# Moving the layer-0 products, the halving and the GpSimd joins to other banks of a two-layer interaction network kernel on eight cores

## The edit

All moves are in constants. In every stage the products of the next layer 0 go from banks 0, 2, 4, 6 to 3, 5, 6, 8, `hi` from 3, 5, 8, 12 to 5, 7, 8, 11, `lo` from 8, 10, 12, 14 to 10, 12, 13, 15, and TensorE's tiles from 12, 14, 16, 18 to 14, 16, 18, 20. What follows them moves by one or two banks. The first stage had all of this two banks late; that shift is gone, so its places change less. `halve` goes from bank 18 to bank 15, and both parts of `finish` follow the GpSimd addition 1, where they followed additions 3 and 4. The last stage keeps its own places.

```diff
@@ -71,16 +71,15 @@
 OWNER_LAST = "AAADADAD" "ADADADAD" "AAADDAAD" "ADAADADD"
 
 
-PE_TILE, PE_16, PE_Z1, PE_ECOL = (12, 14, 16, 18), 21, 12, 29
-ACT_HI, ACT_16, ACT_ECOL, ACT_C0, ACT_KEEP, ACT_Z1 = (3, 5, 8, 12), 10, 31, 21, 25, 30
-DVE_PROD, DVE_P16, DVE_LO, DVE_LO16 = (0, 2, 4, 6), 7, (8, 10, 12, 14), 16
-DVE_HALVE, DVE_C0, DVE_Z0 = 18, 23, 28
+PE_TILE, PE_16, PE_Z1, PE_ECOL = (14, 16, 18, 20), 22, 12, 30
+ACT_HI, ACT_16, ACT_ECOL, ACT_C0, ACT_KEEP, ACT_Z1 = (5, 7, 8, 11), 12, 31, 23, 27, 30
+DVE_PROD, DVE_P16, DVE_LO, DVE_LO16 = (3, 5, 6, 8), 9, (10, 12, 13, 15), 16
+DVE_HALVE, DVE_C0, DVE_Z0 = 15, 24, 29
 DMA_ADDS = (0, 1, 2, 3, 6)
 POOL_GATHER = (0, 1, 2, 3)
-POOL_FINISH, LAST_POOL_FINISH = (3, 4), (2, 3)
+POOL_FINISH, LAST_POOL_FINISH = (1, 1), (2, 3)
 
 POOL_LO = [(0, 2), (0, 2)] + [()] * LAST
-FIRST_LATE = 2
 
 LAST_HALVE, LAST_Z1, LAST_ZT, LAST_TURN, LAST_KEEP = 7, 22, 23, 26, 29
 LAST_FINISH = (18, 24, 30)
...
@@ -483,15 +481,15 @@
                         for item in range(TILES0):
-                            if i == ACT_HI[item] + late:
+                            if i == ACT_HI[item]:
                                 round_tile(c + 2, item)
-                        if i == ACT_16 + late:
+                        if i == ACT_16:
                             round_16(c + 2)
                         if i == ACT_ECOL:
                             keep_ecol(c + 1)
-                        if i == ACT_C0 + late:
+                        if i == ACT_C0:
                             round_c0(c + 2)
-                        if i == ACT_KEEP + late:
+                        if i == ACT_KEEP:
                             keep_c0(c + 2)
...
```

More of the change, by code:

```diff
@@ L477, in iteration @@
             def iteration(c):
-                late = FIRST_LATE if c == 0 else 0
                 for i in range(BANKS1):
@@ L672, in iteration @@
                         for item in range(TILES0):
-                            if i == DVE_PROD[item] + late:
+                            if i == DVE_PROD[item]:
                                 product(c + 2, item)
-                        if i == DVE_P16 + late:
+                        if i == DVE_P16:
                             product_16(c + 2)
                         for item in range(TILES0):
-                            if i == DVE_LO[item] + late and item not in POOL_LO[c + 2]:
+                            if i == DVE_LO[item] and item not in POOL_LO[c + 2]:
                                 sub(c + 2, item)
-                        if i == DVE_LO16 + late:
+                        if i == DVE_LO16:
                             lo_16(c + 2)
-                        if i == DVE_C0 + late:
+                        if i == DVE_C0:
                             low_c0(c + 2)
-                        if i == DVE_Z0 + late:
+                        if i == DVE_Z0:
                             sum_z0(c + 1)
@@ L835, in iteration @@
                         for item in range(TILES0):
-                            if i == PE_TILE[item] + late:
+                            if i == PE_TILE[item]:
                                 contract_hi(c + 2, item)
                                 contract_lo(c + 2, item)
-                        if i == PE_16 + late:
+                        if i == PE_16:
                             contract_16(c + 2)
```

## The computation

```python
e = jnp.stack([tbl_0[ids[:, 0]], ..., tbl_31[ids[:, 31]]], axis=1)      # (1024, 32 fields, 32)
...
x0 = prev = e
for W in (filter_0, filter_1):            # (1, 32*32, 128) and (1, 32*128, 128)
    z = jnp.einsum('bhd,bmd->bhmd', x0, prev)
    z = z.reshape(b, h * m, d)
    prev = jax.nn.relu(jnp.einsum('bpd,pn->bnd', z, W[0]))
    outs.append(prev)
z = jnp.sum(jnp.concatenate(outs, axis=1), axis=-1)                     # (1024, 256)
h = jnp.concatenate([z, dense_ctx], axis=1)
h = jnp.maximum(h @ W_top1 + b_top1, 0.0)
h = jnp.maximum(h @ W_top2 + b_top2, 0.0)
y = h @ W_top3
```

## Baseline

| | us |
|---|---|
| time, median of 3 runs (lowest to highest) | 276.09 (274.98 to 276.32) |
| the profiled execution | 276.0 |
| its span, slowest core (all cores) | 273.7 (267.5 to 273.7) |
| PE, DVE, ACT, POOL busy in the span | 253.2, 217.7, 202.8, 157.4 |
| granted clock, cores 0 to 3 | 0.974, 0.975, 0.981, 0.987 |
| granted clock, cores 4 to 7 | 0.920, 0.919, 0.912, 0.905 |
| mean of L826, L827, L828 (three matmuls of a bank) | 0.423, 0.413, 0.412 |
| mean of the products L580 (median 0.68) | 1.065 |
| mean of a GpSimd addition L349 | 1.844 |
| mean of the two joins, L356 and L362 | 2.691, 1.365 |

### One profiled run, no edit

One profiled execution on the slowest core, in us unless ns is written; L12 is line 12 of the kernel. 1 busy time (PEld: TensorE's weight loads), 2 busy tenths in 40 slices (PEclk: granted clock), 3 DMA queues, 4 the chain that ended last, 5 costly groups with the idle time before them and its releaser, 6 DMA issues.

```text
span 273.7 us, 3842 instructions; the slowest of 8 cores (267.5 to 273.7 us)
## 1 busy us (share of the span) xinstructions
PE 253.2 (93%) x1021; PEld 195.3 (71%) x1021; DVE 217.7 (80%) x591; ACT 202.8 (74%) x678; POOL 157.4 (57%) x123
## 2 busy tenths in 40 slices
PE   7269989968899989999899999999999999999997
PEld 6157867855688757886588858886888778868685
DVE  1349989755997697889887998889787978598991
ACT  2427897449968797779768986899589977997821
POOL 0753858337546925693639553971277136869840
PEclk9959889979988999889998899889988998999999
DMA  6471714993897187737845595739581257120000
GB/s 137 158 180 46 219 64 104 301 238 104 176 227 172 33 218 179 147 61 177 216 87 110 120 233 105 148 58 257 124 159 29 48 86 147 27 51 0 0 2 0
DMA packets 19417, 33.86 MB, mean 124 GB/s; under 512 B 2242, under 2 KB 8772, under 8 KB 19396
## 3 DMA queue, kind: packets, MB, share of 16 engines
q0 software_dynamic: 7856, 15.21, 31.6%
q1 hardware_dynamic: 10964, 17.04, 20.4%
q10 hardware_dynamic: 576, 1.38, 1.9%
HBM read 18.02 MB, written 0.92 MB: 69 GB/s over the span
## 4 chain that ended last, share of the span: by engine, by line
PE 62%; DVE 15%; DMA 10%; ACT 8%; issue 2%; POOL 2%; DVEq 0%; ACTq 0%; POOLq 0%
PE ring L826 16%; PE ring L828 15%; PE ring L827 15%; DVE acc_dve L636 7%; DMA acc_pool<-scaled_t 6%; DVE prod L580 5%; PE acc L807 3%; PE misc L775 2%; DMA rows_sb<-in_rows 2%; ACT acc_pool L473 2%; ACT scaled_t L473 2%; PE acc L801 2%; PE acc L802 2%; DVE lo L586 1%; ACT acc_dve L473 1%
## 5 line engine op out<-in xcount | busy, mean ns | idle before, releaser
L636 DVE SCALAR_TENSOR_TENSOR acc_dve<-ring,ecol,acc_dve 128x128 f32<-128x128 f32 x448 | 125.0, 341 | 31.5 <-PE ring L828 26.3
L473 ACT ACTIVATE scaled_t<-ring,ecol 128x128 f32<-128x128 f32 x384 | 114.0, 397 | 38.1 <-PE ring L828 30.1
L826 PE MATMUL ring<-f1l,c0h 128*128 128x512 f32 x256 | 108.3, 423 | 2.2 <-DVE acc_dve L636 2.1
L827 PE MATMUL ring<-f1h,c0h 128*128 128x512 f32 x256 | 105.6, 413 | 0.0
L828 PE MATMUL ring<-f1h,c0l 128*128 128x512 f32 x256 | 105.6, 412 | 0.0
L347 POOL DMA_DIRECT2D acc_pool<-scaled_t x35 | 36.4, 1041 | 70.4 <-ACT scaled_t L473 55.5
L826 PEld LDWEIGHTS ring<-f1l,c0h 128*128 128x128 f32 x256 | 51.6, 202 | 23.0 <-DVE acc_dve L636 6.0
L828 PEld LDWEIGHTS ring<-f1h,c0l 128*128 128x128 f32 x256 | 51.8, 202 | 11.4
L827 PEld LDWEIGHTS ring<-f1h,c0h 128*128 128x128 f32 x256 | 51.9, 203 | 10.1
L349 POOL TENSOR_TENSOR acc_pool<-acc_pool,scaled_t 128x1024 f32<-128x1024 f32 (+2 forms) x28 | 51.6, 1844 | 9.1 <-DMA acc_pool<-scaled_t 5.0
L473 ACT ACTIVATE acc_pool<-ring,ecol 128x128 f32<-128x128 f32 x128 | 44.4, 446 | 0.0
(11 more groups left out here) (111 smaller groups left out, 183.6 us busy)
## 6 DMA issues: line engine op xcount, KB each, us to landing
acc_pool<-scaled_t POOLq DMA_DIRECT2D x21, 512.0 KB, 5.1
eshift<-scratch SPq DMA_DIRECT2D x28, 256.0 KB, 6.1
e<-scratch SPq DMA_DIRECT2D x21, 256.0 KB, 3.7
acc_pool<-scaled_t POOLq DMA_DIRECT2D x14, 256.0 KB, 8.4
w_raw<-in_w SPq DMA_DIRECT2D x5, 256.0 KB, 4.6
scratch<-emb SPq DMA_DIRECT2D x14, 64.0 KB
w_raw<-in_w ACTq DMA_DIRECT2D x3, 256.0 KB, 8.7
w_raw<-in_wt SPq DMA_DIRECT2D x1, 768.0 KB
```

The costliest lines, as they stand in the source:

```text
L473: one = nc.scalar.activation(into, ring[:, bank, x * N:(x + 1) * N], ACT.Copy, scale=ecol[:, c, k * F + h + x:k * F + h + x + 1])
L636: nc.vector.scalar_tensor_tensor(out=acc, in0=t, scalar=e, in1=acc, op0=ALU.mult, op1=ALU.add).then_inc(mac_done, 1)
L826: pe.matmul(o, ch, f1l[:, h:h + HPB], start=True, stop=False)
L827: pe.matmul(o, ch, f1h[:, h:h + HPB], start=False, stop=False)
```

## Forecast, written ahead of the run

TensorE was taken to bound the middle stages, with 5.7 us idle; some 4 us gained there, about 1 us in the first stages, about 1.2 us back: 3.8 us less, 272.3 us, range 268.8 to 276.4 us.

## Timing with the edit

Change in run time: -2.9%.

| | before | after |
|---|---|---|
| time, median of five runs (us) | 275.74 | 268.32 |
| lowest to highest | 274.98 to 276.32 | 267.10 to 268.88 |
| span of the slowest core | 273.7 (core 4) | 265.5 (core 0) |
| granted clock, cores 0 to 3 / 4 to 7 | 0.97 to 0.99 / 0.91 to 0.92 | 0.94 to 0.95 / 0.97 to 0.98 |

The ratio is 0.971, with a 95% interval of 0.9665 to 0.9755. The kernel became 2.9% faster, about twice the 3.8 us that were forecast, and the time lies just under the forecast range.

What follows compares the result with a forecast made beforehand.

Steps and rivals of the forecast that it cites:

- The mechanism named: First product of a stage: held by GpSimd's 2.45 us addition, taking 3.65 us against a 0.68 us median; moving it frees it.
- 1.2 us back: Joins beside VectorE's lo tile 3 and lo_16, and less room between c0's copy and the transpose: about 1.2 us lost.
- the ceiling of the middle stages: TensorE, slowest core, 61 to 235 us: at most 5.7 us of idle time to win, some 4 expected to go.
- 1 us gained in the first stages: First stages: about 1 us more gained, beside the 4 us of the middle stages.
- The lower bound: Whole kernel: 268.8 us, taken as all idle time gone on every core.
- The clock: Granted clock may fall as TensorE waits less, which keeps the range's upper bound at no change.
- The rival: Third addition's DMA lands late, halving at bank 15 waits: 1 us in each of six stages, about 278 us; slower 0.13.

## Afterwards

### Why the prediction was too small, and half right for the wrong reason

**The main cause.** The gain comes from the halving at bank 15 and both GpSimd joins behind addition 1. With these two moves alone the kernel took 269.4 us where it took 275.0, a ratio of 0.978; all moves together give 0.971. In the kernel before, GpSimd worked without a break around the turn of a stage (the transpose that makes `ecol` for the next one), from the third turn on: addition 4, the second join, addition 5, for example from 143.7 to 149.7 us. That run held two engines. VectorE's first product of the stage waited for it (3.26 us instead of 0.68), and ScalarE waited for the join before its relu and before the first banks of the new stage (6.2 us on core 0 between 60 and 235 us). Behind the product VectorE came late to free a bank of TensorE's ring (0.67 us of waiting at 153.03 us on core 0), and late with `lo` (0.94 us at 157.50 us). With these two moves alone the relu waited for nothing in any stage, and the first product at the same bank took 0.68 us in the third, fourth and fifth of the six stages between the first and the seventh turn on core 0 (before 5.63, 3.26 and 3.26 us); it met addition 5 once more in the sixth (2.26 us). GpSimd's first join waits for the halving, so what the halving gives without the joins was not tried.

**Neither wait alone was worth anything.** With products, hi, lo and tiles moved and the joins left late, products took 0.72 us in the mean but ScalarE's wait grew from 6.2 to 9.0 us, and the time stayed the same (ratio 1.0009). With only the second join moved ahead of addition 4, ScalarE's wait was gone but the product took 4.66 us, and the time did not fall (ratio 1.0042). These two waits lie side by side at the turn: with one of them gone, the other was longer, and a stage took 28.5 us in the mean in the first case, in which the first turn also came 1.8 us later, and 29.2 us in the second, where it took 29.0 us before on the die at full clock. The forecast followed only the one to which TensorE's waits led back and did not mention ScalarE's.

**The mechanism named was right, the change credited with it was wrong.** The forecast said that the first product is held by GpSimd's addition and that moving it three banks back frees it. The hold was real. But with all the other moves made and the products left at their old banks the ratio was 0.9723, no different from 0.971, and the stages were not longer. That the kernel became faster, as forecast, is in this sense luck: the move that was to bring it was not needed, and the one that brought it came along in the same change. What freed the product there was GpSimd's own order, which the forecast booked mainly as a cost: 1.2 us back, for VectorE's work beside the joins and for the copy of `c0`. The first part of that cost is there, lo_16 went from 0.68 to 1.58 us, 0.9 us a stage, but TensorE waited for nothing behind it. The second part, the room between the copy and the transpose, shrank from 1.0 to 0.3 us at the fourth turn of core 0, and TensorE did not wait there either in the middle stages of that core.

**The step that failed: the ceiling of the middle stages.** The forecast took 5.7 us of idle time of TensorE as all there was to win in the middle stages and counted 4 of them; they gave 11.7 us on the slowest cores. The other two terms missed as well, 1 us gained in the first stages (2.9 us were lost) and 1.2 us given back (no wait of TensorE on the slowest core shows it). The lower bound, put as all idle time gone, lay 7.3 us under the time before, and the kernel after went below it. Two things made the ceiling too low. It was read on the profiled core, at a granted clock of 0.92. In the same window the cores of the other die ran at 0.99 to 1.00 and had 8.6 to 11.6 us idle (165.40 us busy of 174.00 on core 0), while a stage took about as long (28.8 us on core 0, and 28.8 to 29.3 us at the lower clock). A lowered clock had filled idle time that was there to be won. And the idle time is less than what a stop costs: a stage of core 0 with 1.6 us of idle time (27.21 us busy of 28.82) came down to 26.5 us at the same clock of 1.00, 2.3 us less, because a wait of 0.67 us set the matmuls back by 0.94 us, and the profile counts the difference as busy. Of the 2.3 us, 1.4 come with the halving and the joins (27.4 us) and 0.9 with the other moves, those of `hi`, `lo` and TensorE's tiles, as the stage is as short (26.5 us) with the products at their old banks. They take TensorE's wait for `lo` from 4.7 to 0.3 us on core 0 between 60 and 235 us. In the times this second part is not separated: the intervals of 0.978 (0.9736 to 0.9825) and 0.971 (0.9665 to 0.9755) overlap.

**The clock.** The forecast kept the range open upward because the clock might fall as TensorE waits less. In the profiled execution of the kernel after one die stood at 0.94 to 0.96 in the middle stages, with TensorE of its slowest core busy for 173.67 of 174.00 us, and its stages took 27.5 us where the other die's took 26.5. With the joins alone, where TensorE still waited 4.7 us, all cores stood at 0.97 to 0.99 in the mean. So about 1 us a stage is given back to the clock on the slower die, and the rest of the gain stays. That the clock falls because TensorE waits less is not shown: before, one die stood at 0.90 to 0.92 in the same window with more waits, and with the products left at their old banks core 0 had 0.99 at 171.90 us busy.

**The first stages.** One microsecond was expected from them; they cost 2.9 us on the slowest cores (first turn 57.3 us before, 60.2 after) and 1.7 us in the median of the eight. On core 0 after, VectorE waited 1.40 us at 39.46 us for the DMA of an operand of `product_16`, TensorE 2.24 us for `lo` at 41.74 us, and 3.20 us for ScalarE's copy at 60.24 us. Part of this is scatter between executions. In the five kernels that kept the old places of the first stage the median of the first turns was 56.2 to 57.5 us, with all its new places 57.9 and 58.0 us, and with only the halving and the joins moved the slowest core had its first turn at 60.0 us and waited 4.3 us for the same copy. So some 1 us goes with the new places, if anything does; what makes the rest stays open.

**The rival.** The other side was to be reached by the third addition's DMA landing late, with the halving waiting for the additions of the stage before. The additions do reach 5 us into the next stage, but between 60 and 235 us the halving waited for them only once on core 0, 1.2 us, and once on core 4, 1.6 us.

The page "SBUF — State Buffer" of the Trainium skill, section "Who interferes with whom", says that a VectorE instruction with two SBUF inputs contends with a GpSimd instruction that reads SBUF, and that the one issued first blocks the other. The traces agree both ways, and the first goes further: the product that started 0.71 us behind the first of two additions took 4.66 us, over both of them, and an addition was drawn out from 2.40 to 2.83 us when the product began 0.13 us ahead of it.

### What to carry to other kernels

When a wait repeats at the same place in every stage, list all engines that wait there, not only the one on the chain, and ask which single piece of work they all wait for; here it was one unbroken run of GpSimd, and removing either consequence gained nothing while breaking up the run gained 2.2%. Read the room for a gain from a core at full granted clock, since a lowered clock makes TensorE look busy in time that is in truth free (5.7 us idle at 0.92, 8.6 us or more at 0.99), and compare the starts of matmuls rather than idle times, since each stop costs more than it shows. A move that looks like a cost (joins beside VectorE's work) should be priced at the place it leaves as well as at the place it enters.

### What the runs showed of the hardware

GpSimd's instructions that follow each other without a gap kept VectorE's two-input instruction out over more than one of them: with the second join moved ahead of addition 4, the product that started 0.71 us into a run of two additions (4.81 us, until 150.50 us) ended only at 151.06 us. A gap let it in: in the kernel before, a product that started 0.3 us into a join of 1.32 us, with 0.82 us free behind it, took 1.59 us and was over before the next addition. VectorE's sums from PSUM (L636, 0.33 to 0.35 us each) and its reduction (0.67 to 0.69 us, once at 144.84 us beside a GpSimd addition) kept their times beside the same GpSimd work.
